# One program for attention and experts: three wide blocks of the fullest expert run while the last query block is routed

### What does this kernel compute?

```python
def gnn(states, adjacency, Wq, Wk, Wv):
    q, k, v = states @ Wq.T, states @ Wk.T, states @ Wv.T
    mask = adjacency.T
    attn = softmax(where(mask, q @ k.T, NEG), axis=1)
    return where(mask, attn, 0.0) @ v

def ffn(x, gate_w, w1, w3, w2):
    weights, indices = top_k(x @ gate_w.T, 2)
    weights = softmax(weights)
    combine = zeros((N, E)).at[arange(N)[:, None], indices].add(weights)
    for e in range(8):
        h = silu(x @ w1[e].T) * (x @ w3[e].T)
        out = out + combine[:, e:e + 1] * (h @ w2[e].T)
    return out

x = x + gnn(layernorm(x), adj, Wq, Wk, Wv)
x = x + ffn(layernorm(x), gate_w, w1, w3, w2)
```

### What was edited?

Both stages are one program; the stage two tensors lie over those of stage one, in an order of which the first expert's weights fall into the last expert's slot. DVE finds, from the counts after block 12 (counted from 0, known by then are blocks 0 to 12), the expert with most rows. Its weights are loaded first, and three wide units of its rows (the FIRSTS) are placed ahead of all others on PE. The gate of block 15 stands on PE behind the first of these units, its ranks inside the second. The tables for the other 43 units are worked out by DVE between chunks of the second unit. POOL splits the third piece of the first expert, then takes turns between routing work and the 24 pieces of all experts, in order. ACT and DVE split the first two pieces of the first expert inside their drain steps. The padding rows of the scatter regions are written by SP at unit 8, and the work on the final gather's row numbers moves from unit 8 to unit 15. The number of units, of rows and of matmuls per unit is as before.

The core of the diff; the unit functions of stage two (matmuls, silu, splits of the hidden layer, output) stand in it as before, and `table` is the old work on the tables cut into 19 parts, less the three first units:

```diff
-        attention(nc, x, adj, wq, wk, wv_t, gate_t, (w1_t, w3_t, w2_t), x1_d, xs_d, ys_d, kept, REGION, WIDES, NARROWS)
-        experts(nc, (w1_t, w3_t, w2_t), x1_d, xs_d, ys_d, out, kept, REGION, WIDES, NARROWS)
+        layer(nc, x, adj, wq, wk, wv_t, gate_t, (w1_t, w3_t, w2_t), x1_d, xs_d, ys_d, out, kept, REGION, WIDES, NARROWS)

...
+    A_INV = 1.0 / W_SCALE
+    PADDED = 8
+    KNOWN = 13
+    assert TOP * KNOWN * QB // E >= FIRSTS * WIDE
...
+        def memory_free(eng):
+
+            eng.wait_ge(s_scores, STEPS)
+            eng.wait_ge(s_evac, STEPS)
+            eng.wait_ge(s_max_t, BLOCKS)
...
             def first_weights():
+                sp.wait_ge(s_soon, 1)
+                e = sp.value_load(kept["first_eid"][0:1, 0:1], min_val=0, max_val=E - 1)
                 sp.wait_ge(s_mask, STEPS)
                 sp.wait_ge(s_mrow_ps, BLOCKS)
-                for i in range(3):
-                    load_piece(sp, weights, stage, i, s_first_w)
+                for k in range(STAGES):
+                    sp.dma_start(stage[:, k, :].rearrange("p (c n) -> p c n", n=weights[k].shape[2]),
+                                 weights[k][bass.ds(e, 1)].rearrange("e (c p) n -> p (e c) n", p=P)
+                                 ).then_inc(s_first_w[k], 16)
+
...
@@ -397,15 +547,27 @@
             for n in range(DRAIN):
                 if n == 2:
                     first_weights()
+                if n == GROUPS:
+                    memory_free(sp)
+                    for r in range(2):
+                        sp.wait_ge(s_scatter[r], 16 * TOP * QT * ((KNOWN + 1 - r) // 2))
+                    for u in range(FIRSTS):
+                        load(u)
                 step(n, PASSES)
+            sp.wait_ge(s_tables, 1)
+            for r in range(2):
+                sp.wait_ge(s_scatter[r], 16 * TOP * QT * BLOCKS // 2)
             sp.wait_ge(s_const, FILLED)
-            pad(sp, range(0, E // 2))
-            for r in range(2):
-                sp.wait_ge(s_x1_out[r], 16 * BLOCKS // 2)
-            for i in range(3):
-                sp.wait_ge(s_first_w[i], 16)
-            sp.wait_ge(s_pad, 16 * E)
-            sp.wait_ge(s_fill, 16 * FILLS)
+            for u in range(FIRSTS, NU):
+                if u == PADDED:
+                    pad(sp, range(E))
+                if u == WIDES:
+                    sp.wait_ge(s_pad, 16 * E)
...
+            for it in range(BLOCKS // 2 - 1):
                 pair(it)
-            for r in range(2):
-                pool.wait_ge(s_scatter[r], 16 * TOP * QT * BLOCKS // 2)
+            second_norm(BLOCKS - 2)
+            scatter(BLOCKS - 3, 1)
...
+
+            def piece(i):
+                e, k = divmod(i, 3)
+                if e == E - 1 and k == 0:
+                    pool.wait_ge(s_y_ps, FIRSTS)
+                pool.wait_ge(s_stage[i % STAGES], 16 * (i // STAGES + 1))
+                split(staged(i, k), e, k)
+                if i + STAGES < PIECES:
+                    load_piece(pool, weights, stage, i + STAGES, s_stage)
+                if k >= 1:
+                    pool.sem_inc(s_ready_13 if k == 1 else s_ready_2, 1)
+
+            memory_free(pool)
+            pool.wait_ge(s_first_w[2], 16)
+            split(staged(2, 2), E - 1, 2)
+            pool.sem_inc(s_first_2, 1)
+            load_piece(pool, weights, stage, 2, s_stage)
+            second_norm(BLOCKS - 1)
+            for k in range(2):
+                pool.wait_ge(s_ehi, k + 1)
+                pool.wait_ge(s_elo, k + 1)
+                load_piece(pool, weights, stage, k, s_stage)
+            scatter(BLOCKS - 2, 0)
+            pool.wait_ge(s_pv, STEPS)
+            piece(0)
+            scatter(BLOCKS - 1, 1)
+            for i in range(1, PIECES):
+                piece(i)
+            pool.wait_ge(s_need, 1)
...
+            for it in range(PASSES):
+                for n in range(SLOTS):
+                    step(n, it)
+            for n in range(12):
+                step(n, PASSES)
+
...
+            def begun(u):
+
+                if u < FIRSTS:
+                    pe.wait_ge(s_elo, 2)
+                else:
+                    pe.wait_ge(s_ready_13, held[u] + 1)
+                pe.wait_ge(s_xr[u % BU], landed(u, BU))
+
+            held = {u: E - 1 for u in range(FIRSTS)}
+            for b in range(WIDES):
+                begun(b)
+                for hc in range(HC):
+                    first_wide(b, hc, held[b])
+                    if b + 1 >= FIRSTS and hc == HC - 1:
+                        if b + 1 == FIRSTS:
+                            pe.wait_ge(s_tables, 1)
+                        held[b + 1] = expert(b + 1)
+                    if hc >= S2_LAG:
+                        second_wide(b, hc - S2_LAG, held[b])
+                    elif b >= 1:
+                        second_wide(b - 1, HC - S2_LAG + hc, held[b - 1])
+                    if b == 1 and hc == 1:
+                        ranks(BLOCKS - 1)
+                if b == 0:
+                    gate(BLOCKS - 1)
+            for s in range(NARROWS):
+                u = WIDES + s
+                begun(u)
+                for j in range(TH):
+                    first_narrow(s, j, held[u])
+                    if j == 0 and u + 1 < NU:
...
-            passes(act, step)
-            pad(act, range(E // 2, E))
+            for it in range(PASSES):
+                for n in range(SLOTS):
+                    step(n, it)
+            for n in range(10):
+                step(n, PASSES)
+            memory_free(act)
+            for k in range(2):
+                act.wait_ge(s_first_w[k], 16)
+                act.activation(split_form(w_all[0], E - 1, k), staged(k, k), ACT.Copy, scale=W_SCALE).then_inc(s_ehi, 1)
+            for n in range(10, 14):
+                step(n, PASSES)
             act.activation(scrap[:, :], col(EXP_SCALE), ACT.Silu)
...
+            def first_experts(part):
+
+                if part == 0:
...
+                if part == 6:
+                    dve.tensor_copy(kept["row0"][:, 0:FIRSTS], most_row[:, 1:1 + FIRSTS]).then_inc(s_soon, 1)
+
+            def table(part):
+
+                kinds = ((1, slice(0, WIDES - FIRSTS), wide_end), (2, slice(WIDES - FIRSTS, NU - FIRSTS), narrow_end))
+                if part == 0:
...
+            for it in range(PASSES):
+                for n in range(SLOTS):
+                    step(n, it)
+                    if it == PASSES - 1 and n >= SLOTS - 3:
+                        first_experts(n - SLOTS + 3)
+            for n in range(11):
+                if n < 4:
+                    first_experts(n + 3)
+                step(n, PASSES)
             for k in range(2):
+                dve.wait_ge(s_ehi, k + 1)
+                dve.scalar_tensor_tensor(split_form(w_all[1], E - 1, k), staged(k, k), W_SCALE,
+                                         split_form(w_all[0], E - 1, k), ALU.mult, ALU.subtract).then_inc(s_elo, 1)
+            for n in range(11, 13):
+                step(n, PASSES)
...
                     elif b >= 1:
                         low_wide(b - 1, HC - 1)
-                    if b >= WIDES // 3:
-                        combine((b - WIDES // 3) * HC + hc)
+                    k = b * HC + hc
+                    if k < 2:
+                        step(13 + k, PASSES)
+                    if k == HC:
+                        step(18, PASSES)
+                    if k == HC + 2:
+                        step(20, PASSES)
+                    if HC + 3 <= k < HC + 6:
+                        for part in range((k - HC - 3) * 7, min((k - HC - 2) * 7, 19)):
+                            table(part)
+                    if b >= COMBINE:
+                        combine((b - COMBINE) * HC + hc)
             for s in range(NARROWS):
```

More of the change, by code:

```diff
@@ L26 @@
 STAGES = 3
+FIRSTS = 3
 def before_start(v):
@@ L107, in attention @@
     FILLS = 8
+    H = weights[0].shape[2]
+    HC = H // P
+    TH = 3
+    HW = H // TH
+    CH = HW // P
+    BU = 3
+    BANKS = 4
+    assert HC % BU == 0 and TH == BU and HW == WIDE
+    S2_LAG = 2
+    Y_LAG = 2
+    COMBINE = WIDES * 3 // 5
+    T_SLOTS = 2
+    SCALE_SLOTS = 8
+    PIECES = 3 * E
+    PARTS = 8
+    PW = TILES // PARTS
+    A_INV = 1.0 / W_SCALE
+    PADDED = 8
+    KNOWN = 13
+    assert TOP * KNOWN * QB // E >= FIRSTS * WIDE
     ctx = ExitStack()
+    place_1, place_2 = ExitStack(), ExitStack()
     with ctx:
         def sb(name, shape, dt):
-            return ctx.enter_context(nc.sbuf_tensor(name, shape, dt))
+            return place_1.enter_context(nc.sbuf_tensor(name, shape, dt))
         def pb(name, shape):
-            return ctx.enter_context(nc.psum_tensor(name, shape, fp32))
+            return place_1.enter_context(nc.psum_tensor(name, shape, fp32))
         def sem(name):
@@ new lines, in layer @@
+        w_2 = [w_all[h][:, :, 2 * DC * H:].rearrange("p e (k d) -> p e k d", d=D) for h in range(2)]
+        xs_both = sb("xs_both", [P, BU, 2 * DC, WIDE], fp16)
```

(248 more changed lines are left out.)

671 lines of the change are left out of this document (219 added, 452 removed).

### What did one profiled run look like?

One profiled execution on the slowest core, in us unless ns is written; L12 is line 12 of the kernel. 1 busy time (PEld: TensorE's weight loads), 2 busy tenths in 40 slices (PEclk: granted clock), 3 DMA queues, 4 the chain that ended last, 5 costly groups with the idle time before them and its releaser, 6 DMA issues. The chain is left out here.

```text
span 1287.2 us, 29278 instructions
## 1 busy us (share of the span) xinstructions
PE 1191.8 (93%) x10676; PEld 1011.8 (79%) x10676; DVE 938.4 (73%) x1702; ACT 676.3 (53%) x1070; POOL 448.9 (35%) x373
## 2 busy tenths in 40 slices
PE   1899999999999999999999986299989999999995
PEld 1788888888888888888888865288868888866663
DVE  4879999999999999999999985433494333344442
ACT  2846666666666666666656654234434344345452
POOL 3500004302320330232033137589997000440486
PEclk7999999999999999999999998599999999999998
DMA  9601022112221220220221031455543212482498
GB/s 316 212 19 49 15 53 67 43 59 51 59 61 33 69 77 15 75 69 28 62 63 43 10 116 56 125 149 162 149 135 91 48 42 51 103 153 42 102 155 187
DMA packets 155655, 109.93 MB, mean 85 GB/s; under 512 B 70720, under 2 KB 148800, under 8 KB 155520
## 3 DMA queue, kind: packets, MB, share of 16 engines
q1 hardware_dynamic: 128208, 60.17, 18.5%
q0 software_dynamic: 16912, 38.02, 12.2%
q10 hardware_dynamic: 10400, 9.87, 2.3%
HBM read 57.49 MB, written 37.03 MB: 73 GB/s over the span
## 5 line engine op out<-in xcount | busy, mean ns | idle before, releaser
L621 PE MATMUL ps_out<-val_hi,p_hi 128*128 128x257 f16 x1024 | 282.6, 276 | 4.9 <-DVE x_io L881 4.1
L621 PE MATMUL ps_out<-val_hi,p_lo 128*128 128x257 f16 x1024 | 280.4, 274 | 0.0
L594 PE MATMUL ps_scores<-qT_hi,kT_lo 128*128 128x256 f16 x1024 | 279.1, 273 | 0.0
L594 PE MATMUL ps_scores<-qT_lo,kT_hi 128*128 128x256 f16 x1024 | 279.1, 273 | 0.0
L594 PE MATMUL ps_scores<-qT_hi,kT_hi 128*128 128x256 f16 x1024 | 279.0, 272 | 0.0
L621 PE MATMUL ps_out<-val_lo,p_hi 128*128 128x256 f16 x1024 | 278.9, 272 | 0.0
L1531 DVE SCALAR_TENSOR_TENSOR ps_ab<-act_a,ps_ab 128x256 f32<-128x256 f32 x213 | 91.4, 429 | 243.7 <-ACT act_a L1462 243.3
L771 ACT ACTIVATE e_sb<-t_sb,scales 128x1024 f32<-128x1024 f32 x128 | 147.2, 1150 | 169.5 <-DVE t_sb L1016 169.4
L1333 PE MATMUL ps_ab<-xs_both,w_hi 128*128 128x256 f16 x1200 | 206.1, 274 | 21.6 <-DVEq L1527 21.6
L452 POOL TENSOR_SCALAR rstd<-mv 128x2 f32<-128x2 f32 x16 | 14.5, 903 | 555.1 <-DVE mv L894 555.1
L1462 ACT ACTIVATE act_a<-ps_ab 128x256 f32<-128x256 f32 x213 | 81.8, 384 | 233.7 <-PE ps_ab L1333 189.4
(11 more groups left out here) (223 smaller groups left out, 2144.9 us busy)
## 6 DMA issues: line engine op xcount, KB each, us to landing
stage<-in_adj SPq DMA_DIRECT2D x64, 256.0 KB, 2.9
stage<-in_w_t POOLq DMA_DIRECT2D x21, 768.0 KB, 5.3
ys_d<-zero SPq DMA_DIRECT2D x7, 1152.0 KB, 11.4
ys_d<-y_sb ACTq DMA_DIRECT2D x25, 256.0 KB
t_sb<-in_x SPq DMA_DIRECT2D x8, 512.0 KB, 8.2
x_io<-in_x SPq DMA_DIRECT2D x16, 256.0 KB, 3.5
x_d<-x_io SPq DMA_DIRECT2D x16, 256.0 KB, 2.2
ys_d<-y_sb ACTq DMA_DIRECT2D x21, 128.0 KB
```

The lines of the kernel that those rows point to most:

```text
L594: last = pe.matmul(ps_s[n % 2][:, s, :], kT[a][:, c, kt * P:(kt + 1) * P], q_t[w][:, r, c, :], start=(i == 0), stop=(i == len(terms) - 1))
L621: last = pe.matmul(ps_o[q][:, 0:width], (p_hi, p_lo)[a][:, slot, s * QB + q * P:s * QB + (q + 1) * P], val[w][:, kt, 0:width], start=(g == ...
```

### What were the times without the change?

| what | value |
|---|---|
| time, median of 3 runs | 1287.44 us (1287.27 to 1288.18) |
| the profiled execution's own time | 1288.89 us |
| its span | 1287.2 us |
| PE busy | 1191.8 us (93%) |
| DVE busy | 938.4 us (73%) |
| ACT busy | 676.3 us (53%) |
| POOL busy | 448.9 us (35%) |
| mean granted PE clock | 0.973 |
| PE busy from 790 to 800, 800 to 810, 810 to 820, 820 to 830 us | 2.82, 0.74, 0.00, 2.40 us |
| granted clock in these four stretches | 0.84, 0.50, 0.50, 0.50 |
| PE busy from 830 to 840 us, clock | 9.85 us, 0.96 |
| last matmul of the last block's value product, start | 792.49 us |
| first matmul of stage two, start | 827.60 us |

### What was predicted before the run?

PE was taken to bound the kernel nearly everywhere except the seam between the stages; 31 + 2 - 4 - 3 - 2 = 24 us gained gave 1264 us, expected between 1257 and 1274 us.

### Faster or slower?

Faster: a run takes 1.5% less time than it did.

The kernel after takes 1267.49 us (median of 4 runs, 1266.5 to 1270.07) against 1287.36 us of the kernel before on the same chip; the ratio is 0.985, with a 95% interval of 0.9831 to 0.9868. It is faster by 19.9 us by the medians, and by 19.3 us (17.0 to 21.8) by the ratio. The profiled execution has a span of 1268.3 us (before: 1287.2 us), and its mean granted clock is 0.98 (0.973).

What follows compares the result with a forecast made beforehand.

Steps and rivals of the forecast that it cites:

- the seam: Stretch between the two stages where PE waits 34.0 us in all and its granted clock falls to 0.50.
- The early units close the idle seam: Between the stages: three wide units, 35.5 us, start near 795 to 797 instead of 827.6 us; 31 us won.
- The clock was forecast to hold: Between the stages: PE's granted clock should not fall, worth another 2 us.
- What the early units give back: In the three early units: losses of 4, 3 and 2 us set against the gain.
- the last block's norm: Between early chunks: DVE waits for this norm, behind POOL's 7.3 us piece, and PE behind DVE; about 4 us.
- late weights: Fourth unit's second layer: POOL has its pieces ready about 837 us, PE wants them near 836; costs 2 us.
- The tables cost 3 us: Early units: the tables, 19 linked parts within three chunks, cost 3 us.
- The rival, POOL holding back each later expert by 4 us: Seven later experts: POOL, later by routing work, makes PE stand still 28 us more; 1292 us; slower given 0.04.

### Why was the prediction right in its sum and wrong in its terms?

- **Time and direction.** The forecast was 1264 us within 1257 to 1274 us, a gain of 24 us. The kernel took 1267.5 us, a gain of 19.9 us. That it came near is luck: the seam was forecast to give all 24 us and gave 12.7, and 10.1 us came from behind it, which was not seen at all. With the one unforeseen gain of the moved DVE work taken back, the new kernel took 1275.36 us (the old one 1288.58 us on that chip), just outside the range.
- **The early units close the idle seam: right.** Of 35.1 us between the last value product and stage two, 3 us were forecast to stay and 31 to be won; 4.4 us stayed and 30.8 us were won. The new wait is 4.0 us for DVE's split of the first weights; in front of it, beside POOL's arithmetic, a gate line of DVE took 2.17 us (0.18 us elsewhere) and the second half of the split 3.01 us (1.74 us for the first half). The clock was forecast to hold, worth 2 us. Before, the first three units took 37.0 us for 35.5 us of chunks, at a granted clock of 0.50 (1.2 GHz) at their start, so 1.5 us could be won; after, the granted clock still dipped to 0.83 and 0.66 in two stretches of 10 us (800 to 810 and 840 to 850 us), the second right behind the wait of 7.2 us, so that gain was not clean.
- **What the early units give back: the failed step.** Forecast: 4 us for the last block's norm, 3 us for the tables, 2 us for late weights, 9 us in all. Measured: the three units took 55.0 us for 35.5 us of chunks, 19.5 us. A wide unit without waits takes 11.8 us. The first took 18.4 us (6.6 over: PE waits 3.3 us for hidden parts that stand behind DVE's norm work, and 2.3 us for the last block's transposed rows), the second 15.1 us (3.3 over), the third 21.5 us (9.7 over). In front of the norm work one line of DVE took 2.67 us where it takes 0.18 us, held until POOL's split of the third piece was done at 802.8 us; that split was taken for 7.3 us and took 9.1 us beside DVE's own (a piece alone takes 6.2 us of arithmetic, and some 7.4 us from one to the next with the issue of its transfer). Late weights cost nothing: the third piece after the two scatters was done at 848.7 us instead of 837 us, but PE wanted it only in its fourth unit, which began at 854.9 us.
- **The tables cost 3 us: mis-sized.** They were counted as a number of short linked operations, at durations taken from a stretch in which POOL only issued transfers. In their new place POOL does arithmetic, and three lines of DVE took 3.00, 2.67 and 2.18 us that take 0.52, 0.38 and 0.17 us when POOL is held back. With POOL held back until the tables were done, the kernel took 1262.39 us instead of 1267.49 us and the third unit 13.3 us instead of 21.5 us. This is the one cause of the shortfall that an experiment isolates.
- **The second unit was not in the sum.** In it the last block's gate weights need exponentials between two SiLUs. The trace shows two table loads of ACT at 1.28 us each there, and PE waits of 1.2 and 0.9 us. This was seen only in the trace, not isolated.
- **Two gains were not in the sum.** The prediction looked only at the seam and put the moved work on the gather's row numbers, like the later read, at nothing without a reason. Moved alone in the old kernel it gave 1279.88 against 1288.58 us (ratio 0.9945, 7.1 us), and the 22 wide units from the fourth on took 261.8 instead of 269.8 us; put back in the new one it left 1275.36 us. With PE's read of the next unit's expert number moved as well, from behind the fourth chunk to behind the sixth, these units took 259.8 us, 2.0 us less and as long as in the new kernel. The trace of the kernel before had shown it: from 940 to 960 us PE was busy for 16.33 of 20 us while DVE was busy for 19.73 us.
- **The rival, POOL holding back each later expert by 4 us: did not occur.** From the fourth unit on each of the 22 takes 11.8 us in the new kernel (one takes 12.1 us: there the row numbers' work starts, and one of its DVE lines, 1.67 us, is held until POOL's last split is done), with no wait for weights.
- **The drain.** From the last score matmul to the last value product it took 46.1 us against 45.1 us before. The search for the fullest expert adds DVE operations there, but two executions with the old drain took 42.7 and 45.1 us, so this 1 us stays open.

The cause of the measured 19.9 us is thus double. With the moved DVE work put back, the new kernel still gains 12.8 us: that is the seam (72.1 us from the last value product to the fourth unit before, 58.6 us in that kernel), in the main the three units that run where PE was idle. The rest came in the 22 wide units behind it, 269.8 us before and 259.8 us after: about 8 us by DVE work moved out of the time in which POOL splits weights, where its small operations were held until POOL's were done, and 2.0 us by the later read of the expert's number. That the first of these gave 7.1 us (4.6 to 9.5) in the old kernel by itself shows that it does not need the early units.

### What carries over to other kernels?

Work that fills an idle seam brings the gap less what its own helpers lose there; price each helper operation by how it ran beside the neighbours it will have, not beside those it had. Before moving small DVE operations, look whether POOL does arithmetic there: each may wait for the POOL operation under way, and a linked chain pays this at every link, while an added wait that held POOL back by 2.3 us was worth 5 us here. Read a diff's side moves as terms of their own, and look over the whole run for stretches where one engine is at 99% and the bounding one dips.

### What did the runs show of the hardware?

- Short DVE operations without a PSUM operand, save reductions, often took 1.7 to 3.0 us beside POOL's weight splits (an addition of 64 elements 2.50 against 0.21 us, a cast of 43 numbers 2.18 against 0.17 us). These ended within 0.2 us of the end of a POOL operation; those of 512 elements ended up to their own 0.7 us later. The DVE products with a PSUM operand kept their 0.41 to 0.43 us in the same stretches, and so did a reduction (0.68 us). So POOL at 93% busy (18.60 of 20 us, from 860 to 880 us in the kernel after) did not slow the steady chunks, in which PE was busy for 20.00 of 20 us, but only the extra work.
- POOL's own operations hardly changed: 3.10 us for the low part, once 3.41 us; but 2.95 and 4.47 us beside DVE's split of the first weights, where 1.47 and 3.10 us are the rule.
